# Values of a step whole behind the last score and maxima matmuls, in an attention and ternary feed-forward kernel

**Trace summary.** The page is one execution under the profiler, slowest core; times in us unless marked ns, Lnnn a source line. Parts: engine busy times, 40 slices in busy tenths (PEclk is TensorE's granted clock), DMA queues, the critical chain, the costliest instruction groups (busy, mean ns, idle before and its releaser), DMA issues.

```text
span 1390.4 us, 32411 instructions
## 1 busy us (share of the span) xinstructions
PE 1354.2 (97%) x12632; PEld 400.1 (29%) x12632; DVE 1292.6 (93%) x1303; ACT 1219.3 (88%) x2430; POOL 778.9 (56%) x1048
## 2 busy tenths in 40 slices
PE   8899999999999999999999999999999999999997
PEld 6122222222222222222222222222222222222224
DVE  6899999999999999999999999999999999999845
ACT  3489999899999999999998999999999999999893
POOL 5633564757556575656637575465756546364243
PEclk9599999999999999999999999999999999999998
DMA  4222131612343131531316123441323313131111
GB/s 151 77 50 75 39 86 42 135 44 72 68 105 87 33 97 41 131 75 42 84 37 153 41 64 79 88 101 29 105 40 82 94 34 89 33 92 29 48 33 46
DMA packets 133324, 99.06 MB, mean 71 GB/s; under 512 B 78549, under 2 KB 119381, under 8 KB 131733
## 3 DMA queue, kind: packets, MB, share of 16 engines
q1 hardware_dynamic: 133028, 96.87, 28.1%
q10 hardware_dynamic: 144, 0.13, 0.0%
HBM read 46.01 MB, written 24.63 MB: 51 GB/s over the span
## 4 chain that ended last, share of the span: by engine, by line
PE 79%; DVE 7%; ACT 7%; POOL 2%; DMA 2%; issue 2%; SPq 1%; DVEq 0%; ACTq 0%; POOLq 0%
PE pv L1300 33%; PE smax L1278 31%; ACT probs L1113 5%; DVE row_max L1719 5%; PE ring L1537 3%; PE ring L1331 3%; PE ring L1501 3%; PE ring L1544 2%; ACT heads L1188 1%; PE ring L1483 1%; PE ring L1515 1%; DMA inv_rows<-inv_sums_dram 1%; ACT rot_in L1086 1%; DVE probs L1716 1%; DMA alpha_sb<-in_L_ffn_alpha 1%
## 5 line engine op out<-in xcount | busy, mean ns | idle before, releaser
L1719 DVE TENSOR_REDUCE row_max<-smax 128x1 f32<-128x1024 f32 x1008 | 1169.3, 1215 | 46.1 <-PE smax L1278 40.8
L1113 ACT ACTIVATE probs<-ring 128x512 f32<-128x512 f32 x2048 | 1100.7, 598 | 94.6 <-PE ring L1331 70.9
L1331 PE MATMUL ring<-q_rows,k_rows 50*128 50x512 f16 x2048 | 639.0, 384 | 1.9 <-DMA q_rows<-max_rows 1.8
L1300 PE MATMUL pv<-probs,v_cols 128*32 128x256 f32 (+1 forms) x7096 | 625.7, 424 | 6.1 <-ACT heads L1188 6.1
L1278 PE MATMUL smax<-k_rows,q_rows 48*128 48x512 f16 x2016 | 614.7, 385 | 7.6 <-DVE row_max L1719 4.1
L1278 PEld LDWEIGHTS smax<-k_rows,q_rows 48*128 48x128 f16 x2016 | 112.7, 94 | 458.7 <-DVE row_max L1719 245.1
L1300 PEld LDWEIGHTS pv<-probs,v_cols 128*32 128x32 f32 x7096 | 139.8, 108 | 345.7 <-issue 190.2
L1331 PEld LDWEIGHTS ring<-q_rows,k_rows 50*128 50x128 f16 x2048 | 131.7, 93 | 54.0 <-ACT probs L1113 47.6
L655 POOL TENSOR_TENSOR attnT<-pairs,inv_rows 128x512 f32<-128x512 f32 x31 | 39.5, 1275 | 186.8 <-DMA inv_rows<-inv_sums_dram 186.8
L994 POOL TENSOR_SCALAR row_unit<-row_max 128x16 f32<-128x16 f32 x64 | 16.7, 261 | 148.4 <-ACT max_parts L1132 148.0
L333 POOL TENSOR_SCALAR sf_nm<-sf_bn 128x4 f32<-128x4 f32 x15 | 3.4, 226 | 88.0 <-DVE sf_bn L1708 88.0
(11 more groups left out here) (226 smaller groups left out, 1040.7 us busy)
## 6 DMA issues: line engine op xcount, KB each, us to landing
q_stage_dram<-q_parts SPq DMA_DIRECT2D x48, 256.0 KB, 2.5
q_rows<-q_stage_dram SPq DMA_DIRECT2D x30, 384.0 KB, 5.6
res<-in_L_attn_x SPq DMA_DIRECT2D x16, 512.0 KB, 4.2
pairs<-heads SPq DMA_DIRECT2D x63, 128.0 KB
inv_rows<-inv_sums_dram SPq DMA_DIRECT2D x31, 256.0 KB
out<-res SPq DMA_DIRECT2D x15, 512.0 KB, 3.8
x_in<-in_L_attn_x SPq DMA_DIRECT2D x7, 1024.0 KB, 6.8
k_rows<-k_stage_dram SPq DMA_DIRECT2D x62, 96.0 KB, 2.9
```

The costliest lines, as they stand in the source:

```text
L1113: eng.activation(probs[:, s % PSLOTS, j, :], ring[:, (h.base + n) % RING, :], ACT.Exp, scale=score_unit).then_inc(ring_read, 1)
L1300: mm = eng.matmul(pv[j * VCOLS:(j + 1) * VCOLS, cols], v_cols[:, g, kt, :], probs[:, s % PSLOTS, j, cols], start=(kt == 0 and first == 0), ...
L1331: eng.matmul(ring[:, (h.base + n) % RING, :], k_rows[at:to, g, kt * P:(kt + 1) * P], q_rows[at:to, h.qc, g * KVP + j // 2, :], start=True, ...
L1719: eng.tensor_reduce(row_max[:, g % 2, at:at + 1], smax[:, side, :, :].rearrange("p c n -> p (c n)"), AX.X, ALU.max).then_inc(max_read, 1)
```

**Old kernel.**

| | before |
|---|---|
| time, median of 3 | 1387.01 us (1386.96 to 1394.78) |
| profiled execution, own time | 1392.4 us |
| its span in the profile | 1390.4 us |
| mean granted TensorE clock | 0.985 |
| PE (TensorE matmul) busy | 1354.2 us, 97% |
| DVE (VectorE) busy | 1292.6 us, 93% |
| ACT (ScalarE) busy | 1219.3 us, 88% |
| POOL (GpSimd) busy | 778.9 us, 56% |

**Reference program.**

```python
def _L0_attn_ref(x, Wq, Wk, Wv, Wo):
    ...
    scores = jnp.einsum('bhqd,bhkd->bhqk', q, k) / jnp.sqrt(jnp.float32(D))
    p = jax.nn.softmax(scores, axis=-1)
    o = jnp.einsum('bhqk,bhkd->bhqd', p, v)
    o = o.transpose(0, 2, 1, 3).reshape(B, S, D)
    return o @ Wo
...
x = L0_attn_x
x = x + _layernorm(_L0_attn_ref(_layernorm(x, axis=-1), L0_attn_Wq, L0_attn_Wk, L0_attn_Wv, L0_attn_Wo), axis=-1)
x = x + _layernorm(_L0_ffn_ref(_layernorm(x, axis=-1), L0_ffn_weight, L0_ffn_alpha, L0_ffn_bias), axis=-1)
return x
```

**Modification.** In a step in which maxima matmuls run (`s < self.maxima`), the values of the step two back now stand whole, 512 queries, behind the fourth pair of score and maxima matmuls. Before, the first 256 queries stood behind the second pair and the other 256 behind the fourth. Steps with a projection job had them whole already, and the steps of the last half without maxima keep the two halves.

```diff
     def values_at(self, s):
 
         kinds = [job[0] for job in self.jobs_behind(s, 1)]
-        if kinds and kinds[0] not in ("XT", "VN"):
+        if s < self.maxima or kinds and kinds[0] not in ("XT", "VN"):
             return {3: ALL}
         return {1: (0, 1), 3: (1, 2)}
```

**Effect.** Change in run time: +4.5%.

The kernel became slower: 1452.39 us median (1451.44 to 1453.45) against 1387.01 us, a ratio of 1.0449 with a 95% interval of 1.0425 to 1.0472.

A forecast was written before the change was run, and what follows sets the result against it. The prediction took a TensorE-ScalarE loop through the three-slot ring, 2.41 us a step, as the bound: 355 steps x 0.20 = 71 us, less 18 us absorbed, so 53 us slower, 1440 us, between 1415 and 1463.

The forecast's parts named there:

- Step 1: In a step with halves: removing one of two score-to-values turns cuts TensorE's own work from 2.21 to about 1.97 us.
- Step 2: In a changed step: fourth score matmul awaits ScalarE's first read, whole values behind it; loop 2.41 us, 0.20 more than before.
- Step 3: Across the kernel: about 355 steps change, 23 of 32 in most halves; 355 x 0.20 = 71 us.
- Step 4: Longer steps absorb part of 2.6 us per half of waits for VectorE's statistics; at most about 40 us, taken as 18.
- The way to the other side: ScalarE runs ahead, fourth score matmul doesn't delay values, VectorE catches up: about 1370 us; faster by over 1% given 0.04.

**Why the prediction was right, and what was off in its sum.**

The kernel runs in halves (512 queries of one batch row), each of 32 steps, and in a step TensorE computes four score tiles of 512 queries, beside them the maxima matmuls of a later group, and the values of the step two back. The change put the values of a step as one block of 512 queries behind the last of the four score matmuls, instead of as two blocks of 256 queries, one behind the second and one behind the fourth. The kernel went from 1387.01 to 1452.39 us. The prediction said slower, at 1440 us within 1415 to 1463, by a loop between TensorE and ScalarE.

**Main cause, shown.** Score tiles go through a ring of three banks, and a step has four. The fourth score matmul must wait until ScalarE has read the first tile, and the whole values stand behind that matmul in program order, ahead of the next step's first tile. Each step that changed and had nothing else in it went from 2.21 to 2.46 us. With exponentials cut to 64 of 512 queries in both kernels, the loss fell from about 65 us to 7.8 us (1374.72 against 1382.55). With row maxima over 512 of 1024 keys in both it stayed at 67.4 us (1378.42 against 1445.85). So it is ScalarE's time in the loop, and not VectorE's in the maxima, that the change exposes.

Why two blocks don't pay this: the first block of values stands ahead of the second pair of score matmuls. A step of the kernel before, timeline (start us, us, engine, line):

```profile
602.26 0.39 PE L1331 MATMUL ring<-q_rows,k_rows 50*128 50x512 f16 x1
...
602.49 0.38 PE L1331 MATMUL ring<-q_rows,k_rows 50*128 50x512 f16 x1
...
602.79 0.64 PE L1300 MATMUL pv<-probs,v_cols 128*32 128x256 f32 x8
...
603.37 0.39 PE L1331 MATMUL ring<-q_rows,k_rows 50*128 50x512 f16 x1
...
603.60 0.38 PE L1331 MATMUL ring<-q_rows,k_rows 50*128 50x512 f16 x1
```

The first block of values, 603.37 - 602.79 = 0.58 us, puts the fourth score matmul 603.60 - 602.26 = 1.34 us behind the first. In the step after it stood 1.15 us behind the first, released by ScalarE; so before, ScalarE had read the first tile by the time that the fourth needed its bank. That a fourth ring bank would loosen the loop is argued and not shown: ring, maxima and values hold 3 + 4 + 1 banks. The Trainium skill ("PSUM — Partial Sum Buffer", Specifications (TRN2)) gives eight banks to a partition; that all are taken agrees with the kernel's allocations, and no run here tried another split.

**Step 1, TensorE gets shorter: right.** The prediction said that a step without one of its two turns (from score matmuls to values and back) would need 1.97 us of TensorE, against 2.21. With both ScalarE's and VectorE's work shortened, the change did make the kernel faster, 1351.11 to 1305.47 us, the plain step 2.21 to 2.09 us; the remaining 0.12 us over 1.97 is the wait of the fourth score matmul on a narrow exponential (0.77 us behind the first, where three distances of 0.22 make 0.66). A turn costs because score matmuls follow each other at 0.22 us while values start 0.31 us behind the last one, and because two blocks of values of 0.57 us take more than one of 1.00. The Trainium skill ("TensorEngine Tiling (Array Packing)", Key Properties) says that a change of tiling mode drains TensorE; the score matmuls use one side of 64 rows of the array and the values tiles of 32 columns, and the 0.31 against 0.22 us agrees. The data type changes there too (f16 to f32 in the rows), and no run here tells the two apart.

**Step 2, the loop of 2.41 us: right in kind, 0.05 us short.** The prediction added the loop up from five terms: 0.50 us from the first score matmul to its exponential, 0.545 for the exponential, 0.05 for the release of the fourth score matmul, 0.31 to the values and 1.00 for them. The trace after has 0.50, 0.65 from the exponential's start to the fourth matmul, 0.31 and 1.01, so 2.47 us. The term that was mis-sized is the exponential. 0.545 us is half of the 1.09 us that two in a row took; one alone takes 0.59 us from start to end, and the release comes behind its end. Three lines of the kernel after:

```profile
627.84 0.59 ACT L1113 ACTIVATE probs<-ring 128x512 f32<-128x512 f32 x1
...
637.24 2.06 ACT L1113 ACTIVATE probs<-ring 128x512 f32<-128x512 f32 x4 [0.40 <-PE ring L1331]
...
637.88 0.09 PEld L1331 LDWEIGHTS ring<-q_rows,k_rows 50*128 50x128 f16 x1 [0.45 <-ACT probs L1113]
```

From the start of the first of the four exponentials to the weight load of the fourth score matmul it is 0.64 us, that is 0.59 and the 0.05 that the prediction had for the release. In a row each further exponential adds only (2.06 - 0.59) / 3 = 0.49 us. A loop pays the latency of one instruction, a busy engine its pace. The Trainium skill ("Perfetto Trace Analysis", Optimizing Scalar/DVE Operations) says that the recorded time of an instruction holds a write acknowledgement that overlaps with the next one. The four exponentials of a step, 2.06 us together against 0.59 for one alone, agree. The same figure also corrects what the prediction took for ScalarE's pace, 2.18 us for the four of a step: ScalarE needs about 4 x 0.49 = 1.96 us, and was further from the limit of the step than it said.

**Step 3, how many steps: nearly right.** It took 355 changed steps. The records of whole values went from 1064 to 4000, eight to a step, which is 367 steps. Times 0.25 us that would be 92 us.

**Step 4, what is absorbed: near by luck, and for most of it for another reason.** The prediction took 18 us off, as waits for VectorE's statistics that longer steps would hide. It had found 2.6 us of such waits in a half, as what was left of 81.0 us once all nine projection steps were counted at 2.95 us. That count was wrong: in six halves that are alike (second halves of batch rows 1 to 6) the projection steps take 2.95 to 3.49 us, together 28.8 us and not 26.6. With short row maxima such a half of the kernel before took 81.48 us against 81.68, so VectorE held only 0.2 us of it.

What did absorb in these halves: the transposition of maxima at the end of a step takes a ring slot, four times in a half, and the kernel before already paid the ring's wait in the step behind it:

```profile
605.46 0.22 PE L1454 MATMUL ring<-ident_h,max_parts 128*32 128x128 f16 x1
...
605.62 0.39 PE L1331 MATMUL ring<-q_rows,k_rows 50*128 50x512 f16 x1
...
606.04 0.09 PEld L1331 LDWEIGHTS ring<-q_rows,k_rows 50*128 50x128 f16 x1 [0.32 <-ACT probs L1113]
```

Such a step took 2.42 instead of 2.21 us; with narrow exponentials it was 2.21. After the change it takes 2.46, only 0.04 more, and 4 x 0.21 = 0.84 us of a half is not paid twice. A projection step late in the half even went from 3.24 to 3.08 us. In all, 23 x 0.25 = 5.75 us became 86.01 - 81.68 = 4.33 us. Over the whole, 92 us became 59.3 us in the profiled spans and 65.4 us in the medians.

The rest lies at the two ends, and there the prediction's reason has a part. From first score matmul to first score matmul, the 14 halves between the first and the last grew by 3.9 to 4.6 us each. The first half grew by only 1.45 us (84.03 to 85.48); the low level of the granted clock (0.50) lasted up to 71.3 us of the span before and 67.5 us after, and one of its steps that ran across these times took 3.96 us before and 2.62 after, so the clock can explain a part of this. The 31 distances of the last half went from 80.52 to 78.91 us, 1.6 us shorter; with short row maxima in both kernels they went from 77.01 to 78.52, 1.5 us longer. So in the last half the kernel before did wait for VectorE, and the change hid some 3 us of that. But with short row maxima everywhere the loss was still 67.4 us and not 92, so some 24 us of what was absorbed had nothing to do with VectorE's maxima.

So the errors in size pulled opposite ways: 0.05 us too little in each of 367 steps made 18 us, twelve steps too few 2 us, and an absorption of 92 - 65 = 27 us in place of 18 took 9 us back. The forecast of +53 us stood near the measured +65, in part by that luck.

**The way to the other side: shown to need another kernel.** It said that if ScalarE ran ahead, the fourth score matmul wouldn't hold the values and about 1370 us would result. With exponentials over 64 of 512 queries (and VectorE at full work) the changed kernel took 1382.55 us and still no less than the halved one with the same exponentials, since VectorE's maxima then held most of its steps: of 126 plain steps in the 14 halves between the first and the last, 95 took over 2.20 us, where a step that is not held took 2.09; only with both shortened did the change gain.

**What to carry to other kernels.**

Before blocks of work on the bottleneck engine are joined to save a turn, count the ring: if the work between two blocks needs one buffer more than there is, the last item waits for the consumer, and the whole joined block waits behind it. Splitting a long block between the items refills the ring, and was worth 0.25 us in a plain step here. That is as much as the saved turn could have given at the most (2.21 - 1.97 = 0.24 us), and twice what it gave with both other engines' work shortened (0.12 us). In the sum of such a loop use the start-to-release time of a single instruction, not its pace in a row; and a step of the same kernel that already has the joined form gives most of the terms.

**What the runs showed of the hardware.**

- Wide exponentials of 128x512 took 2.06 us for four in a row, so 0.49 us for each further one, but one alone 0.59 us, and 0.65 us from its start to the start of the matmul that it releases. Two narrow ones of 128x64, where their tiles came 0.22 us apart, took 0.40 us.
- Four values matmuls over 512 columns (eight records in the profile) hold TensorE for 1.00 us up to the next score matmul, and four over 256 columns for 0.57 us, so two halves cost 0.14 us more than one whole, besides the second lead-in of 0.31 in place of 0.22 us.
- VectorE showed as 93% busy before, yet cutting its maxima to one bank (busy 828.1 us, 60%) took only 14.8 us off the kernel (1393.22 to 1378.42, the latter one execution). Its busy share didn't make it the limit of the plain step, which stayed at 2.21 us.
